# Weight means from chunk sums on GpSimd, a transposed dense weight and joined column halves, in a one-core transformer-like kernel

**Trace summary.** How to read it: one execution, slowest core, us unless ns; L and a number is a source line. 1 busy time by engine, 2 the same in 40 slices (tenths; PEclk the granted TensorE clock), 3 DMA queues, 4 the chain that set the end, 5 groups by cost and what they waited for, 6 DMA issues and landing times.

```text
span 281.7 us, 4762 instructions
## 1 busy us (share of the span) xinstructions
PE 271.4 (96%) x1596; PEld 235.6 (84%) x1596; DVE 229.5 (81%) x458; ACT 150.8 (54%) x274; POOL 147.4 (52%) x186
## 2 busy tenths in 40 slices
...
GB/s 223 376 332 181 357 122 349 23 0 3 0 0 3 0 0 2 0 0 3 0 1 2 0 2 0 0 3 0 2 1 0 2 0 2 1 0 5 0 300 296
DMA packets 9976, 18.26 MB, mean 65 GB/s; under 512 B 1056, under 2 KB 1568, under 8 KB 9952
## 3 DMA queue, kind: packets, MB, share of 16 engines
...
## 4 chain that ended last, share of the span: by engine, by line
PE 79%; POOL 8%; DVE 6%; issue 4%; ACT 1%; DVEq 1%; POOLq 0%; ACTq 0%
PE m_bank L864 60%; PE t_bank L955 11%; PE m_bank L1025 5%; POOL y_tok L480 3%; DVE x_tok L848 3%; POOL y_tok L493 2%; POOL rstd L431 1%; PE m_bank L856 1%; PE m_bank L915 1%; PE t_bank L961 1%; POOL ve L430 1%; DVE y_tok L841 1%; DVE odd_lo L707 1%; DVE st L700 1%; POOL nbias L434 1%
## 5 line engine op out<-in xcount | busy, mean ns | idle before, releaser
L700 DVE BATCH_NORM_STATS2 st<-x_tok 128x6 f32<-128x512 f32 x64 | 43.6, 681 | 0.5 <-DMA x_tok<-in_L_attn_a_x 0.4
L493 POOL TENSOR_TENSOR y_tok<-y_tok,x_tok 128x512 f32<-128x512 f32 x16 | 20.9, 1329 | 38.3 <-ACT y_tok L649 38.3
L864 PE MATMUL m_bank<-ffn_hi,even_hi 128*128 128x512 f32 x96 | 39.2, 408 | 0.0
L864 PE MATMUL m_bank<-ffn_lo,even_hi 128*128 128x512 f32 x96 | 37.6, 391 | 0.0
L864 PE MATMUL m_bank<-ffn_hi,even_lo 128*128 128x512 f32 x96 | 37.5, 391 | 0.0
L430 POOL TENSOR_SCALAR ve<-mv 128x1 f32<-128x1 f32 (+1 forms) x31 | 9.2, 297 | 39.3 <-DVE mv L701 37.7
L473 POOL TENSOR_TENSOR y_tok<-y_tok,bias_f 128x512 f32<-128x512 f32 x16 | 20.6, 1300 | 16.6 <-ACT y_tok L594 16.6
L864 PE MATMUL m_bank<-odd_hi,wqkv_hi 128*128 128x256 f32 x96 | 27.8, 290 | 1.1 <-ACT y_tok L594 1.1
L864 PE MATMUL m_bank<-odd_lo,wqkv_hi 128*128 128x256 f32 x96 | 27.1, 283 | 0.0
L864 PE MATMUL m_bank<-odd_hi,wqkv_lo 128*128 128x256 f32 x96 | 27.1, 282 | 0.0
L431 POOL TENSOR_TENSOR rstd<-ve,half 128x1 f32<-128x1 f32 (+1 forms) x31 | 23.6, 762 | 2.6
...
## 6 DMA issues: line engine op xcount, KB each, us to landing
...
```

The source lines that it names most:

```text
L493: pool.tensor_tensor(y_tok[:, n, :], y_tok[:, n, :], x_tok[:, n, :], ALU.add).then_inc(done[kind], 1)
L700: link(dve.bn_stats(st[:, at % 2, :], x_tok[:, n, :]))
L864: ins = pe.matmul(bank, a, w, start=(first and n == 0), stop=(last and n == count - 1))
```

**Timings so far.**

- device time, median of 3: 284.21 us
- the profiled execution: 283.48 us, span 281.7 us
- TensorE matmul (PE) busy: 271.4 us, 96%
- VectorE (DVE) busy: 229.5 us, 81%
- ScalarE (ACT) busy: 150.8 us, 54%
- GpSimd (POOL) busy: 147.4 us, 52%
- granted TensorE clock, in tenths of full speed: 9 (90% or more) in every slice

**Reference program.**

```python
x = x + attn_a(_layernorm(x), w1, w2, b2, sparse_mask)
x = x + ffn(_layernorm(x), weight, bias, centroids, assignments)
x = x + attn_b(_layernorm(x), Wqkv, bqkv, Wo, bo)
x = x + ffn(_layernorm(x), weight, bias, centroids, assignments)

# attn_a
attn = jnp.einsum('ds,td->st', w1, w2) * sparse_mask
y = jnp.einsum('bds,st->bdt', x, attn) + b2
return jax.nn.gelu(y, approximate=False)
# ffn
dots = jax.nn.softmax(x @ centroids.T / TEMPERATURE, axis=-1)
hits = dots > THRESHOLD
query_sel = jnp.any(hits, axis=1)
cluster_sel = jnp.any(hits, axis=0)
row_sel = cluster_sel[assignments]
dense = x @ weight.T + bias
out = jnp.where(query_sel[:, None] & row_sel[None, :], dense, 0)
# attn_b: qkv from one product, one head of 128, softmax, product with v, then Wo
```

**Modification.** GpSimd adds the four chunks of the masked weight (`asum`) and of the dense weight (`fsum`); each sum is split, and two matmuls with the matrix of 1/512 give the mean (`colmean`, `ffnmean`). The dense weight comes transposed from the host, as w2 does already; VectorE subtracts its mean (`fcent`), ScalarE writes its high part (`fhi`) and GpSimd its low part (`flo`). Most of the halves of q, k, v, pv, cl2 and cl4 become one step over 512 columns (`h01`): 9 pairs of q, k and v, the 4 of pv, 6 of the 8 of the cluster scores. The last tile of the last layer (batch 3, tile 3) is instead done in two halves through product, blend, masked copy and store. The lists of all engines have new orders, and four warm-up matmuls stand for six.

```diff
-WARM = 6
+WARM = 4
...
-attn.0.0 attn.0.2 attn.0.1 attn.1 attn.2 last.0 last.1 last.2 last.3 T.x1.0.3 T.x1.0.1 T.x1.0.0 colmean.2
-y1.0.3.c201 colmean.0 colmean.1 T.x1.0.2 y1.0.3.c3 colmean.3 y1.0.0.c12 y1.0.1.c3210 y1.0.0.c03 T.ffn.0.3
-y1.0.2.c2301 T.ffn.0.2 T.ffn.0.0 y1.1.1.c123 T.x2.0.3 y1.1.3.c231 y1.1.1.c0 y1.1.3.c0 y1.1.2.c1203 T.ffn.0.1
-y1.1.0.c02 T.x2.0.0 y1.1.0.c31 T.x2.0.1 T.x2.0.2 dn2.0.3.c120 T.cen.0.0 dn2.0.0.c31 T.x2.1.1 dn2.0.0.c02
...
+attn.0.0 attn.0.1 attn.0.2 attn.1 attn.2 last.0 T.x1.0.1 last.1 T.x1.0.0 last.2 last.3 T.x1.0.2 T.x1.0.3
+y1.0.2.c2 y1.0.0.c2 y1.0.2.c3 colmean y1.0.0.c30 y1.0.2.c0 y1.0.1.c3 y1.0.3.c1 y1.0.0.c1 y1.0.2.c1 y1.0.1.c02
+y1.0.3.c02 y1.0.1.c1 y1.0.3.c3 y1.1.0.c20 T.x2.0.2 ffnmean T.x2.0.0 y1.1.1.c201 y1.1.0.c1 y1.1.2.c213 y1.1.0.c3
+y1.1.1.c3 y1.1.2.c0 T.x2.0.1 y1.1.3.c012 T.x2.0.3 y1.1.3.c3 dn2.0.2.c0312 dn2.0.0.c30 T.cen.0.0 dn2.0.1.c01
+dn2.0.0.c21 dn2.0.1.c2 dn2.0.3.c32 T.x2.1.2 T.x2.1.1 dn2.0.1.c3 dn2.0.3.c10 T.x2.1.3 cl2.0.h01 y1.2.3.c2
+y1.2.2.c1 y1.2.3.c1 y1.2.0.c0 y1.2.3.c3 y1.2.2.c2 y1.2.3.c0 y1.2.1.c0 T.x2.1.0 y1.2.2.c03 y1.2.0.c13 y1.2.1.c1
+tc.2.0 y1.2.1.c3 y1.2.0.c2 y1.3.2.c130 y1.2.1.c2 y1.3.2.c2 cl2.1.h01 dn2.1.2.c30 tc.2.1 dn2.1.2.c1 y1.3.3.c2
+dn2.1.0.c3 dn2.1.2.c2 y1.3.3.c03 T.x2.2.2 y1.3.3.c1 T.x2.3.2 T.x2.2.0 y1.3.1.c2 dn2.1.0.c10 y1.3.1.c03
...
-q.0.h0 k.0.h0 q.0.h1 v.0.h1 k.0.h1 T.x3.1.1 v.0.h0 T.x3.1.3 sc.0.0 T.x3.1.2 sc.0.1 T.x3.1.0 sc.0.3 sc.0.2
-T.v.0.0 k.1.h0 q.1.h0 q.1.h1 T.p.0.0 T.p.0.1 T.p.0.3 T.p.0.2 k.1.h1 v.1.h1 v.1.h0 sc.1.3 pv.0.h1 sc.1.1 T.x3.2.2
...
+T.x3.0.2 dn2.3.0.c310 dn2.2.3.c1 T.x3.0.1 T.x3.0.0 k.0.h1 q.0.h1 k.0.h0 v.0.h1 q.0.h0 v.0.h0 T.x3.1.3 T.x3.1.0
+T.x3.1.2 T.x3.1.1 sc.0.2 sc.0.1 sc.0.0 sc.0.3 T.v.0.0 T.p.0.2 k.1.h01 q.1.h01 T.p.0.1 T.p.0.3 v.1.h01 T.p.0.0
...
-dn4.3.0.c2 dn4.3.1.c321 dn4.3.2.c2 dn4.3.0.c3 dn4.3.3.c1 dn4.3.1.c0 dn4.3.3.c203
...
+bestT.4 dn4.3.0.c3 mask.4 dn4.3.0.c1 dn4.3.1.c3 dn4.3.0.c2 dn4.3.1.c01 dn4.3.2.c31 dn4.3.0.c0 dn4.3.2.c2
+dn4h.3.3.0 dn4h.3.3.1 dn4.3.2.c0
...
-out.2.2 out.2.3 blend4.3.1 out.3.0 out.3.1 blend4.3.3 out.3.2 out.3.3
+out.3.1 out.3.0 blend4.3.2 blend4h.3.3.0 out.3.2 blend4h.3.3.1 outh.3.3.0 outh.3.3.1
...
-rstd.1.0.0 rstd.1.0.1 rstd.1.0.3 rstd.1.0.2 fmean.0 fmean.1 fmean.2 fmean.3 alo.1 alo.2 xlo.1.1 alo.3 xlo.1.3
-alo.0 xlo.1.2 xlo.1.0 rstd.1.1 cmean xlo.2.1 xlo.2.0 rstd.2.0 bias2.0.1 xlo.2.3 latehi.2 rstd.1.2 latehi.3
...
+rstd.1.0.1 rstd.1.0.0 rstd.1.0.2 rstd.1.0.3 asum.1 asum.2 asum.3 alo.2 fsum.1 fsum.2 xlo.1.0 fsum.3 alo.0
+xlo.1.1 alo.1 xlo.1.2 alo.3 rstd.1.1 cmean xlo.1.3 flo.1 flo.0 flo.3 flo.2 xlo.2.2 rstd.2.0 xlo.2.0 xlo.2.3
...
+        a_sum = y_tok[:, 0, :]
+        a_sum_hi, a_sum_lo = [wqkv_hi[:, :, :].rearrange("p k n -> p (k n)")[:, i * D:(i + 1) * D] for i in range(2)]
+        f_sum = y_tok[:, KC, :]
+        f_sum_hi, f_sum_lo = [wqkv_lo[:, :, :].rearrange("p k n -> p (k n)")[:, i * D:(i + 1) * D] for i in range(2)]
...
-                        sp.wait_ge(*done_at("T", *[("ffn", 0, t) for t in every]))
+                        sp.wait_ge(*done_at("flo"))
...
+                elif kind == "asum":
+                    k, = key
+                    pool.wait_ge(*done_at("mask_attn", (k,)))
+                    if k > 1:
+                        pool.wait_ge(*done_at("asum", (k - 1,)))
+                    else:
+                        pool.wait_ge(*done_at("mask_attn", (0,)))
+                    pool.tensor_tensor(a_sum, attn_f[:, 0, :] if k == 1 else a_sum, attn_f[:, k, :],
+                                       ALU.add).then_inc(done[kind], 1)
+                elif kind == "fsum":
+                    k, = key
+                    if k > 1:
+                        pool.wait_ge(*done_at("fsum", (k - 1,)))
+                    else:
+                        pool.wait_ge(*landed("ffn"))
+                        pool.wait_ge(*done_at("w1lo"))
+                    pool.tensor_tensor(f_sum, ffn_raw[:, 0, :] if k == 1 else f_sum, ffn_raw[:, k, :],
+                                       ALU.add).then_inc(done[kind], 1)
+                elif kind == "flo":
+                    c, = key
+                    pool.wait_ge(*done_at("fhi", (c,)))
+                    pool.tensor_tensor(ffn_lo[:, c, :], ffn_raw[:, c, :], f32(ffn_hi[:, c, :]),
                                        ALU.subtract).then_inc(done[kind], 1)
+                elif kind == "shi":
+                    act.wait_ge(*done_at("asum"))
+                    act.activation(a_sum_hi, a_sum, ACT.Copy).then_inc(done[kind], 1)
+                elif kind == "fshi":
+                    act.wait_ge(*done_at("fsum"))
+                    act.activation(f_sum_hi, f_sum, ACT.Copy).then_inc(done[kind], 1)
+                elif kind == "fhi":
+                    c, = key
+                    act.wait_ge(*done_at("fcent", (c,)))
+                    act.activation(ffn_hi[:, c, :], ffn_raw[:, c, :], ACT.Copy).then_inc(done[kind], 1)
...
+                elif kind == "slo":
+                    dve.wait_ge(*done_at("shi", ()))
+                    dve.tensor_tensor(a_sum_lo, a_sum, f32(a_sum_hi), ALU.subtract).then_inc(done[kind], 1)
+                elif kind == "fslo":
+                    dve.wait_ge(*done_at("fshi", ()))
+                    dve.tensor_tensor(f_sum_lo, f_sum, f32(f_sum_hi), ALU.subtract).then_inc(done[kind], 1)
+                elif kind == "fcent":
+                    c, = key
+                    dve.wait_ge(*done_at("ffnmean", ()))
+                    dve.tensor_tensor(ffn_raw[:, c, :], ffn_raw[:, c, :], bank_of("ffnmean")[:, :],
+                                      ALU.subtract).then_inc(done[kind], 1)
...
-                elif kind in ("fstat", "cstat"):
-                    k = key[0] if kind == "fstat" else KC
-                    part = P if kind == "fstat" else NC
-                    raw = ffn_raw[:, k, :] if kind == "fstat" else cen_raw
-                    dve.wait_ge(*landed("ffn" if kind == "fstat" else "cen"))
-                    link(dve.bn_stats(fst[0:part, k, :], raw))
-                    dve.bn_aggr(fmv[0:part, k, :], fst[0:part, k, :]).then_inc(done[kind], 1)
+                elif kind == "cstat":
+                    dve.wait_ge(*landed("cen"))
+                    link(dve.bn_stats(fst[0:NC, KC, :], cen_raw))
...
+                elif kind in ("blend4h", "outh"):
+
+                    b, t, h = key
+                    n = b * TPB + t
+                    cols = slice(h * D // 2, (h + 1) * D // 2)
+                    if kind == "blend4h":
+                        dve.wait_ge(*done_at("dn4h", key))
+                        dve.wait_ge(*done_at("xb", (b, t)))
+                        dve.wait_ge(*done_at("prob", (4, b)))
+                        dve.scalar_tensor_tensor(out=y_tok[:, n, cols], in0=bank_of("dn4h", *key)[:, cols],
+                                                 scalar=rq[:, 1, n:n + 1], in1=y_tok[:, n, cols],
+                                                 op0=ALU.mult, op1=ALU.add).then_inc(done[kind], 1)
+                    else:
+                        dve.wait_ge(*done_at("mask", (4,)))
+                        dve.wait_ge(*done_at("blend4h", key))
+                        dve.copy_predicated(x_tok[:, n, cols], bank_of("mask", 4)[:, cols].bitcast(I32),
+                                            y_tok[:, n, cols]).then_inc(done[kind], 1)
...
+                elif kind == "ffnmean":
+                    bank = bank_for("ffnmean")[:, :]
+                    pe.wait_ge(*done_at("fslo", ()))
+                    pe.matmul(bank, mean_of[:, :], f_sum_hi, start=True, stop=False)
+                    pe.matmul(bank, mean_of[:, :], f_sum_lo, start=False, stop=True).then_inc(done[kind], 1)
                 elif kind == "colmean":
-
-                    c, = key
-                    bank = bank_for("colmean")[:, :] if at in FIRST else bank_of("colmean")[:, :]
-                    pe.wait_ge(*done_at("rawlo", (c,)))
-                    pe.matmul(bank, mean_of[:, :], raw_hi[:, c, :], start=at in FIRST, stop=False)
-                    ins = pe.matmul(bank, mean_of[:, :], raw_lo[:, c, :], start=False, stop=at in LAST)
-                    if at in LAST:
-                        ins.then_inc(done[kind], 1)
+                    bank = bank_for("colmean")[:, :]
+                    pe.wait_ge(*done_at("slo", ()))
+                    pe.matmul(bank, mean_of[:, :], a_sum_hi, start=True, stop=False)
+                    pe.matmul(bank, mean_of[:, :], a_sum_lo, start=False, stop=True).then_inc(done[kind], 1)
...
+                    if kind == "dn4h":
+                        t, h = key[1:]
+                        cols, outs = slice(t * P, (t + 1) * P), slice(h * D // 2, (h + 1) * D // 2)
+                        hi, lo = clustered_in(b)
+                        pe.wait_ge(*split("x4", b, [t]))
+                        ins = products(bank[:, outs], [((hi[:, c, cols], lo[:, c, cols]),
```

(95 more changed lines are left out.)

106 lines of the change are left out of this document (31 added, 75 removed).

**Predicted.** TensorE was taken to bound the kernel, busy 271 of 281.7 us. From 284.2 us, 5.4 us of savings, 1.5 us of new waits and about 0.3 us of removed waits gave 280.0 us, range 277.0 to 282.9.

**After the run.** New time over old: 0.9951, so close to no change.

The changed kernel takes 282.91 us, median of 22 runs (281.04 us the fastest), beside 284.16 us for the kernel before on the same chip: a ratio of 0.9951, 95% interval 0.9934 to 0.9969. That is 1.4 us or 0.5% less by the ratio (0.9 to 1.9 us by its interval; 1.3 us by the medians), where 4.2 us were forecast. One run on either side was disturbed, and the ratio leaves both out.

What follows compares the result with a forecast made beforehand.

Steps and rivals of the forecast that it cites:

- The half of the saving that lies in the opening: On TensorE: no transposes of the dense weight, 1.8 us less, and four fewer mean matmuls, 0.9 us less.
- The step that failed: TensorE sets the time, so work that leaves it before the last stage leaves the time almost one for one; 5.4 us.
- The expected new wait: TensorE ahead of y1 of batch 1, at 29 to 45 us: some 1.5 us of new waits on GpSimd's low parts.
- The joined halves: On TensorE in q, k, v, pv and cluster scores: 204 joined pairs give back 0.013 us each, 2.7 us.
- The end: Halving the last tile shortens the last store but adds instructions on nearly saturated VectorE: nothing, within 0.5 us either way.
- The warm-up: At the start: two fewer warm-up matmuls run before the loads have landed and are worth nothing.
- GpSimd's part: Six additions and four subtractions of about 1.3 us each on GpSimd delay low parts by 1 to 2 us.

**Why the prediction was right in its direction and wrong in its size.**

**The main cause.** The forecast took 5.4 us off TensorE and expected 4.2 us of it in the time; the kernel gained 1.4 us (284.16 to 282.91 us, ratio 0.9951). The half of the saving that lies in the opening, 2.7 us ahead of the first layer's batch 1, never reached the time, because the operands of the first layer's products came no sooner: TensorE did less work and waited instead. Before, the first product of batch 1 began at 33.01 us with TensorE at work without a break from 15 us on. After, with six mean matmuls of 0.23 us and three transposed blocks of 0.44 us less ahead of it, it should have begun at 30.3 us; it began at 34.86 us. TensorE stood 2.35 us waiting for a low part of the tokens that VectorE wrote at 21.0 to 21.7 us, and then ran nine products at half clock, 3.7 us instead of 2.1 us. These two are 3.95 of the 4.6 us; a late start more than accounts for the rest, as the second chunk of the weight's products began at 9.36 us and not at 8.37 us. This start lay between 8.43 and 9.40 us in the other changed kernels, and what sets it stays open. It is not the main cause: a kernel that had it at 8.62 us still began batch 1 at 32.75 us.

The profiled runs side by side, in us; each variant is the changed kernel with one thing different:

| kernel | second weight chunk begins | first layer begins | wait there | batch 1 begins |
|---|---|---|---|---|
| before | 8.37 | 18.85 | none | 33.01 |
| changed | 9.36 | 21.82 | 2.35, then half clock | 34.86 |
| six warm-up matmuls | 9.17 | 21.64 | 2.29 | 33.12 |
| halves done apart | 8.62 | 21.25 | 2.14 | 32.75 |
| wait filled with matmuls | 9.31 | 21.91 | filled | 33.39 |
| opening in another order | 9.40 | 20.14 | 0.66 ahead, 0.73 and 0.43 behind | 33.38 |

None comes near 30.3 us; at full clock they stand where the kernel before stood.

**Another order did not mend it.** With the opening in another order the single wait became four of 0.66, 0.73, 0.43 and 0.29 us on three engines. The first layer began 1.7 us sooner, but batch 1 began at 33.38 us, no sooner than the 33.1 us of a run with the long wait and the full clock. The time was 282.5 us. In that stretch (22 to 24 us) VectorE was busy 2.00 of 2.00 us. The matmuls and transposes that the change removed had been covering time in which the next operands were not ready. Which engine of the three bounds it is only partly settled. Cutting the dense weight's three chunk sums on GpSimd to 16 columns brought 1.4 us by the medians (281.1 us), so GpSimd holds part of it; and the sums of the sparse weight may hold VectorE up, as one of its subtractions took 1.71 us beside them and 0.68 us elsewhere. A lighter VectorE, or a kernel without the sparse weight's sums, was not tried.

**The step that failed** is the first one of the prediction, that what leaves TensorE before the last stage leaves the time almost one for one. Of its 5.4 us the 2.7 us of the opening did not. The step rested on a busy share of 96% and a chain of waits that was all TensorE. Such a chain says that nothing else was late at the old pace; it does not say how far behind the others were. They were right behind: in the kernel before, VectorE's low part for the first product of the layer ended at 18.74 us and the product began at 18.85 us. The expected new wait was put at 29 to 45 us, on GpSimd's low parts, and at 1.5 us. It came at 19.5 us and on VectorE, 2.35 us: the operands of the first products (raw weight chunk to high part to low part, and the transposed tokens the same way) had no slack there, in either order.

**The clock was not in the sum at all.** In the profiled run the clock fell to half behind the wait, and the nine products cost 3.7 - 2.1 = 1.6 us more. The 21 runs that the ratio counts lie in two groups, six from 281.0 to 282.1 us and 15 from 282.7 to 284.2 us, with medians of 281.5 and 283.1 us. Two such groups, 1.5 to 2.1 us apart, are there with six warm-up matmuls and with the halves apart as well, the kernels with a wait of 2.1 us or more at that place; with the wait filled by ten idle f32 matmuls all five runs lay between 281.5 and 282.4 us, and with the opening in another order all six between 281.9 and 282.8 us. That the 15 longer runs lost the clock at this place is inferred from this, not seen.

The mean clock of a run does not tell it. The profiled run has 0.988, from this fall (0.54 over 3.7 us) and from one at the end, where TensorE has no more work (0.69 over 5.2 us). The profiled run with six warm-up matmuls has 0.994 from the end alone, and four of the 15 longer runs list 0.994 too.

Not all of the loss stays, either. Batch 1 began 1.7 us later in the run with the half clock than in that one, but the span was only 1.1 us longer, since TensorE then waited 0.6 us less for ScalarE ahead of a transpose of the attention; the half clock first:

```profile
143.70 0.63 PE L1025 MATMUL t_bank<-ident,xn_odd 128*128 128x128 f32 x4 [1.14 <-ACT xn_odd L553]
...
142.64 0.63 PE L1025 MATMUL t_bank<-ident,xn_odd 128*128 128x128 f32 x4 [1.78 <-ACT xn_odd L553]
```

As an estimate, the clock costs 15/21 of 1.6 us, some 1.1 us on average, and the sum comes to 5.4 - 2.7 - 1.1 = 1.6 us, measured 1.4 us. That it closes so well is partly luck, as terms of up to 1 us that it leaves out happen to cancel: the wait ahead of the last mask matmul is 0.9 us shorter, a dense product of 0.68 us more stands ahead of that matmul, and two waits in the middle take 0.5 us more than before.

The Trainium skill, "TensorE: Matmul & The Clock Gate", section "What's actually happening", says that the gate follows how busy the array has lately been and runs free of the kernel's start. The traces fit this: a wait of 2.35 us was followed by the half clock in one profiled run, and one of 2.29 us by the full clock in another.

**The joined halves were right.** Forecast: 204 joins at 2 x 0.120 - 0.227 = 0.013 us each, 2.7 us. Done apart again, the kernel took 285.2 us, 2.3 us more than with the joins. They are more than the whole gain; without them the change makes the kernel slower (ratio 1.0032). Taken within the two groups of runs the difference is the same, 2.3 and 2.2 us.

**The end was right.** From the last mask matmul to the end it is 15.8 us before and 15.7 us after; VectorE is saturated with masked copies there (10.00 of 10.00 us busy from 265 to 275 us), and the halved last tile shows no gain there. No run takes the halving alone away, so that it is worth nothing by itself is not shown.

**The warm-up was right.** With six warm-up matmuls the changed kernel took 282.8 us, against 282.9 us with four.

**GpSimd's part was right in price, and close in size by luck.** The forecast had 1.5 us of new waits on GpSimd's low parts at 29 to 45 us. The profiled changed kernel has none there, as TensorE came late already. With the opening in another order there is one of 0.29 us, and the three dense sums cut short bring 1.2 to 1.4 us; that is near 1.5 us, but it is another kernel and only three of the ten additions and subtractions. A sum or a low part over 512 columns takes 1.30 us, as it did before. The Trainium skill, "GPSIMD Engine Reference", section "Elementwise — side-by-side cycle accounting", has a two-operand f32 add at about twice VectorE's time; here it is 1.30 us on GpSimd against 0.68 us for the same shape on VectorE.
